# First token block's turns, convolutions and way back moved one unit sooner in a two-layer fp32 block

**Profiler page.** How to read it: one execution, slowest core, us unless ns; L and a number is a source line. 1 busy time by engine, 2 the same in 40 slices (tenths; PEclk the granted TensorE clock), 3 DMA queues, 4 the chain that set the end, 5 groups by cost and what they waited for, 6 DMA issues and landing times. The chain is left out here.

```text
span 456.2 us, 6746 instructions
## 1 busy us (share of the span) xinstructions
PE 447.9 (98%) x2006; PEld 362.6 (79%) x2006; DVE 406.4 (89%) x623; ACT 308.0 (68%) x539; POOL 342.0 (75%) x277
## 2 busy tenths in 40 slices
PE   7999999999999999999999999999999999999997
PEld 5877878878888888886788888888888777787875
DVE  3799999989999899999999899999999979787641
ACT  5567687666666776775676666797887889696310
POOL 3539999869999987998998889998998998231100
PEclk8899999999999999999999999999999999999999
DMA  8574643441000002000000140001000001111112
GB/s 300 193 238 138 223 142 102 176 181 50 1 1 0 1 2 92 2 0 2 0 0 2 34 164 0 1 1 61 33 1 2 0 1 43 50 48 46 46 63 77
DMA packets 11316, 28.73 MB, mean 63 GB/s; under 512 B 1264, under 2 KB 1648, under 8 KB 10000
## 3 DMA queue, kind: packets, MB, share of 16 engines
q1 hardware_dynamic: 11136, 28.04, 17.5%
q10 hardware_dynamic: 144, 0.26, 0.2%
HBM read 24.10 MB, written 4.19 MB: 62 GB/s over the span
## 5 line engine op out<-in xcount | busy, mean ns | idle before, releaser
L468 PE MATMUL psum<-mixed,wgu 128*128 128x512 f32 x896 | 247.5, 394 | 0.3 <-DVE wd L1048 0.2
L978 DVE SCALAR_TENSOR_TENSOR acc<-psum,kc,acc 128x512 f32<-128x512 f32 x336 | 233.8, 742 | 2.1 <-ACT acc L649 1.2
L468 PEld LDWEIGHTS psum<-mixed,wgu 128*128 128x128 f32 x896 | 166.4, 188 | 40.0 <-DVE resid L989 2.3
L887 POOL TENSOR_TENSOR resid<-resid,part 128x512 f32<-128x512 f32 x112 | 145.7, 1300 | 2.3 <-ACT part L661 1.9
L480 PE MATMUL psum<-hid,wd 128*128 128x512 f32 x448 | 137.1, 391 | 0.0
L649 ACT ACTIVATE acc<-psum,kc 128x512 f32<-128x512 f32 x112 | 76.4, 683 | 60.4 <-PE psum L468 45.0
L869 POOL TENSOR_TENSOR acc<-acc 128x512 f32<-128x512 f32 x56 | 74.7, 1334 | 40.2 <-ACT acc L641 38.6
L480 PEld LDWEIGHTS psum<-hid,wd 128*128 128x128 f32 x448 | 83.9, 188 | 19.0 <-DVE acc L978 1.0
L989 DVE SCALAR_TENSOR_TENSOR resid<-psum,kc,resid 128x512 f32<-128x512 f32 x112 | 82.7, 741 | 0.0
L661 ACT ACTIVATE part<-psum,kc 128x512 f32<-128x512 f32 x112 | 75.9, 679 | 0.1
L875 POOL TENSOR_TENSOR hid<-acc,hid 128x512 fp32r<-128x512 f32 x56 | 73.1, 1306 | 1.5 <-ACT hid L654 1.5
(11 more groups left out here) (114 smaller groups left out, 378.5 us busy)
## 6 DMA issues: line engine op xcount, KB each, us to landing
load<-codes SPq DMA_DIRECT2D x22, 256.0 KB, 3.3
resid<-codes SPq DMA_DIRECT2D x20, 256.0 KB, 3.1
load<-x_rows SPq DMA_DIRECT2D x4, 1024.0 KB, 6.1
resid<-x_phase SPq DMA_DIRECT2D x4, 1024.0 KB, 6.0
out<-acc SPq DMA_DIRECT2D x16, 256.0 KB, 2.0
load<-lora_a SPq DMA_DIRECT2D x1, 1024.0 KB, 4.8
load<-lora_b SPq DMA_DIRECT2D x1, 1024.0 KB, 5.1
kx<-k_raw SPq DMA_DIRECT2D x3, 256.0 KB, 5.8
```

What stands on the lines that cost most here:

```text
L468: last = pe.matmul(t, wgu_v[:, it, kind, g, :], mixed_v[:, tb % 2, half, g, :], start=(half == 0), stop=(half == 1))
L887: pool.tensor_tensor(r, r, part[:, n % 3, :].rearrange("p (b o) -> p b o", b=BB), ALU.add).then_inc(added, 1)
L978: dve.scalar_tensor_tensor(a, bank(name, u, g), sgu[:, u % IT, kind, g:g + 1], a, ALU.mult, ALU.add).then_inc(freed["dve"], 1)
```

**Old kernel.**

| | before |
|---|---|
| median of 3 runs | 457.12 us (457.07 to 458.45) |
| the profiled execution's own time | 458.0 us |
| span of the profiled execution | 456.2 us |
| TensorE matmul busy | 447.9 us (98%) |
| VectorE busy | 406.4 us (89%) |
| GpSimd busy | 342.0 us (75%) |
| ScalarE busy | 308.0 us (68%) |
| mean granted TensorE clock | 0.992 |

**Computes.**

```
x = x + ffn0(cond0(x))   # cond0: a 32x32 mix of the rows, weights chosen per sample by a small MLP
                         # ffn0:  dot(silu(h @ gate) * (h @ up), down), 4-bit codes with scales, I = 1792
x = x + ffn1(cond1(x))   # cond1: grouped 1-D convolution along the 512 columns (9 taps, 4 groups) + context
                         # ffn1:  h @ kernel + bias + per-sample LoRA + shared LoRA
```

**Change tried.**

`FIRST_TURN` goes from `UNITS - 12` to `UNITS - 13`, so that the turns of block 0 stand in steps 43, 45, 47 and 49, its convolutions in 46, 48, 50 and 52, and its way back in 47 to 54. The blocks after it keep their steps. The zeroing of the edge columns of the second input tile, which was done together with the first tile's, is now done right before the second tile's own turn, and ScalarE waits for one zeroing at q = 0 and for two from q = 1.

```diff
-FIRST_TURN = UNITS - 12
+FIRST_TURN = UNITS - 13
...
-                act.wait_ge(pads, 3 if q > NG else 2)
+                act.wait_ge(pads, 3 if q > NG else min(q + 1, 2))
...
-                    if q in (0, NG + 1):
-                        for n in ((0, 1) if q == 0 else (NG + 1,)):
-                            dve.memset(places(around(n))[:, :, 0:S:S - 1].bitcast(F32), 0.0).then_inc(pads, 1)
+                    if q in (0, 1, NG + 1):
+                        dve.memset(places(around(q))[:, :, 0:S:S - 1].bitcast(F32), 0.0).then_inc(pads, 1)
                     turn(q)
```

**Predicted.** The prediction took VectorE to bound the kernel where the change acts. Its terms summed to 0 us on the path, at most about 0.7 us of gain; it forecast 456.8 us, range 455.2 to 458.3 us.

**After the run.** About level: a run takes 0.46% more time than it did.

The kernel became slower. The median of 12 runs is 459.48 us (458.41 to 460.40), against 457.22 us (456.37 to 459.00) in 12 runs of the kernel before. The ratio is 1.0046, with a 95% interval of 1.0035 to 1.0057. The forecast range ended at 458.3 us and its likeliest case was no change.

What follows compares the result with a forecast made beforehand.

Steps and rivals of the forecast that it cites:

- likeliest case: Whole kernel: time within 0.3% of before, given a chance of 0.52.
- VectorE is the limit: Around unit 53, VectorE is busy 5.99 of 6 us, dense up to step 57; the change removes none of its work.
- The dense stretch keeps its length: Up to step 57: context add (0.65 us) and split (1.31 us) move one step sooner, still before layer one ends.
- The gain on the wait before the LoRA down product, and its loss again: At 368.96 us TensorE's 0.73 us wait allows a start up to 0.7 us earlier, given back by the product at 378.22.
- ScalarE's extra 0.6 us in step 54 fits in its 0.76 us wait: Step 54: ScalarE's added 0.6 us is absorbed by its existing 0.76 us wait, costing nothing.
- The way to end slower: Steps 46 to 52: convolutions meet LoRA products, VectorE's work bunches, TensorE starves it about 2 us, giving 459 us; slower: 0.20.

**Why the prediction was wrong.**

**The cause of the outcome.** From 259 us, TensorE's last mixing product, to the LoRA part of the first linear tile (L562) the change costs 1.7 us by the traces. That is a ratio of 1.0037, inside the measured 1.0035 to 1.0057. The largest part, 0.97 us, is lost between TensorE's first LoRA product in step 45 and its third LoRA B product in step 53, and there stands one long wait of TensorE, in step 51: 1.19 us in its row of weight loads, 0.75 us in that of its matmuls. The change moved VectorE's split of channel group 1 (L1033, a 128x512 subtraction) to the end of step 50. There GpSimd had its first remainder of the second FFN's kernel (L897, a subtraction of the same size) to do. The two ran into each other, and the split took 1.80 us instead of 0.68 us. Behind it VectorE had the context add and transpose of group 2 and only then the LoRA remainder (L1048), which gives back a PSUM bank that TensorE needs for a gate or up tile. TensorE stood still until 335.43 us. With GpSimd's one instruction moved a step later, and the rest of the change kept, the split took 0.68 us, the wait was gone, and that stretch fell from 56.45 to 55.32 us, against 55.48 us before the change. The span fell from 457.8 to 456.4 us, and the ratio to before from 1.0046 (1.0035 to 1.0057) to 1.0005 (0.9990 to 1.0019), each from its own set of runs. The traces put 1.1 us of the change on this one meeting.

**"VectorE is the limit", so equal VectorE work gives equal time: this is the step that failed.** VectorE was indeed busy 5.95 to 5.99 of 6 us. But TensorE's matmuls stood at 6.00 of the same 6 us, before and after, and in the changed kernel the chain that ended last stays on TensorE from 335.43 to 372.67 us. Where two engines are both full and tied to each other by eight PSUM banks, the sum of either one's work does not settle the time. The question is when each bank comes back against when it is wanted. In the kernel before, the bank of the first LoRA B tile came back at 332.72 us, with TensorE's next four products running on from 332.47 us. After the change it came back 2.66 us later, at 335.38 us. Of this, 0.20 us is that VectorE came to this place later (331.48 against 331.28 us), and 2.46 us is work that now stands ahead of the release, 1.12 us of it the split's extra length. TensorE came to the same four products only 1.58 us later (334.05 against 332.47 us), 1.1 us of it for one more convolution ahead of them.

**"The dense stretch keeps its length": the split was taken as 1.31 us wherever it stands.** Its four instances in block 0 lasted 0.86 to 1.44 us before and 1.14 to 1.80 us after, and 0.68 us where no GpSimd instruction ran beside it. Each of the eight ended 0.54 or 0.55 us after the GpSimd instruction that had begun last before it, so its length went with how much of that instruction was left. The trace of before shows this too, and the forecast put the effect at nothing.

**The gain on the wait before the LoRA down product, and its loss again: right.** The 0.73 us wait went to zero. The product that needs its result still waited for VectorE, and so for ScalarE's queue, which waits for GpSimd's product of unit 55. The forecast was that nothing is left of the gain, and that holds. TensorE was only 0.30 us late at the LoRA down product (369.26 against 368.96 us), but GpSimd was already 1.38 us late at 355.65 us, worked from there with hardly a gap, and began its product of unit 55 1.60 us late, at 371.19 us.

**"ScalarE's extra 0.6 us in step 54 fits in its 0.76 us wait": not quite, and something next to it was missed.** The wait was used up: ScalarE's LoRA piece began 0.32 us after TensorE's product for it had ended (361.03 and 360.71 us), where before it was 0.04 us (359.87 and 359.83 us). VectorE came to its part of it only at 363.05 us, so this cost nothing. In the same step, though, the split of group 3 at 361.24 us now met GpSimd's last remainder, which took 1.77 us instead of 1.30 us. The stretch from the third LoRA B product to L562, which holds it, is 0.21 us longer. With only groups 0 and 1 moved, GpSimd's last remainder took 1.31 us and this stretch was 27.94 us, as before (27.95 us). With groups 0 to 2 moved it took 1.30 us, but a later one of GpSimd's, at 367.76 us, met the split of group 3 and took 1.83 us, and the stretch was 28.28 us. That fits GpSimd's longer pieces as the cause of the 0.21 us, but no run took such a meeting away alone.

**The way to end slower: near the right time, 459 us, by luck.** It said that VectorE's work would bunch, which it did, but also that TensorE would starve VectorE when convolutions and LoRA products meet in a step. It was VectorE that kept TensorE waiting. With the LoRA remainder put ahead of the transpose back, the 1.19 us wait fell to 0.39 us, but the ratio only to 1.0035 (1.0020 to 1.0050), as VectorE was late for the next banks too.

**What stays open.** Some 0.4 to 0.5 us are lost around steps 43 and 44, where the first turn now stands one step sooner: TensorE takes 35.9 to 36.0 us from its last mixing product to its first LoRA product in every run with that turn moved, and 35.5 us before. In the changed kernel its weight loads wait four times for VectorE's sums there, 0.23 to 0.36 us each, where before there is one wait of 0.26 us. With the gate selection moved away from the turn by one step, the stretch is still 35.9 us. No run left that turn in its old place with the rest moved. The medians of the two kernels differ by 2.3 us and the traces by 1.6 to 1.7 us; the traces, of one execution each, do not say where the rest is.

**What to carry to other kernels.**

When two engines are both full, moving work of one ahead of a release that the other waits for can change the time even though no work is added; list, for each moved piece, which buffer releases it now stands ahead of. A duration read from the trace belongs to its place: look at the spread of the same instruction, and at what another engine was doing in its long instances, before moving it. Where two pieces meet, look at whether the one with slack can move: here GpSimd's piece, one step later, took 1.13 us out of one stretch and lengthened none of the others by more than 0.06 us.

**What the hardware showed that was not expected.**

VectorE's subtraction of two SBUF tiles (L1033, 128x512) and GpSimd's subtractions of the same size (L897) did not run side by side in these traces. With GpSimd 0.03 us ahead, VectorE took 1.80 us and GpSimd 1.28 us. With VectorE 0.02 us ahead, VectorE took 0.68 us and GpSimd 1.82 us. Each time the one that came first kept its length, and the other ended 0.55 us (GpSimd first) or 1.16 us (VectorE first) after it, not far from its own full length later (0.68 and 1.3 us). VectorE's context add, which has one input in PSUM (L1020), ran its usual 0.68 us inside GpSimd's 1.82 us.

The Trainium skill, "SBUF — State Buffer", section "Who interferes with whom", says that a VectorE instruction with two inputs in SBUF contends with a GpSimd instruction that reads SBUF, and that issue order decides which of them blocks. By that rule, the trace agrees: 1.80 and 1.28 us in the one order, 0.68 and 1.82 us in the other.
